# First row's q and k projection: contraction outermost, four token chunks at once, in four pairs of PSUM banks

**Trace summary.** The page is one execution under the profiler, slowest core; times in us unless marked ns, Lnnn a source line. Parts: engine busy times, 40 slices in busy tenths (PEclk is TensorE's granted clock), DMA queues, the critical chain, the costliest instruction groups (busy, mean ns, idle before and its releaser), DMA issues.

```text
span 1494.5 us, 19710 instructions
## 1 busy us (share of the span) xinstructions
PE 1426.4 (95%) x7360; PEld 1169.8 (78%) x7360; DVE 823.7 (55%) x1512; ACT 395.8 (26%) x676; POOL 238.3 (16%) x199
## 2 busy tenths in 40 slices
PE   6999999999999998665999999999999999999998
PEld 5888888888888887453888888888888888888886
DVE  4778787878787877959225234333253342432513
ACT  4413131323232323213222222222222222222221
POOL 4130303030302021435201101001010010010200
PEclk9999999999999999665999999999999999999999
DMA  6000202020201012747000102002010020020000
GB/s 238 24 6 1 84 0 84 1 83 7 77 13 71 19 60 82 186 105 187 29 1 26 42 0 67 0 0 67 0 39 28 0 67 0 0 67 0 28 1 29
DMA packets 40637, 67.95 MB, mean 45 GB/s; under 512 B 9184, under 2 KB 9312, under 8 KB 40448
## 3 DMA queue, kind: packets, MB, share of 16 engines
q1 hardware_dynamic: 40608, 67.56, 14.3%
HBM read 51.82 MB, written 15.73 MB: 45 GB/s over the span
## 4 chain that ended last, share of the span: by engine, by line
PE 53%; DVE 2%; issue 1%; DMA 0%; SPq 0%; ACT 0%; POOL 0%; POOLq 0%; DVEq 0%
PE pup L1003 8%; PE pup L1004 8%; PE pup L1005 8%; PE pdn L1003 8%; PE pdn L1004 8%; PE pdn L1005 8%; PE pxa L1024 2%; PE pxa L1054 1%; PE pxa L1016 1%; DVE w_new L232 1%; PE pxa L1044 0%; PE pxa L1045 0%; DMA mask_s<-in_mask 0%; DVE x_tok L1277 0%; PE pxa L1032 0%
## 5 line engine op out<-in xcount | busy, mean ns | idle before, releaser
L1192 DVE TENSOR_TENSOR hid_l<-hid,hid_h 128x512 fp32r<-128x512 f32 x128 | 95.0, 742 | 448.1 <-ACT hid_h L1152 447.9
L1151 ACT ACTIVATE hid<-pup,bup_s 128x512 f32<-128x512 f32 x128 | 88.2, 689 | 524.9 <-PE pup L1005 524.9
L1003 PE MATMUL pdn<-wd_h,hid_h 128*128 128x512 f32 x512 | 206.2, 403 | 0.0
L1003 PE MATMUL pup<-x_h,w_h 128*128 128x512 f32 x512 | 203.3, 397 | 0.0
L1004 PE MATMUL pup<-x_h,w_l 128*128 128x512 f32 x512 | 202.9, 396 | 0.0
L1005 PE MATMUL pup<-x_l,w_h 128*128 128x512 f32 x512 | 202.5, 395 | 0.0
L1004 PE MATMUL pdn<-wd_h,hid_l 128*128 128x512 f32 x512 | 202.3, 395 | 0.0
L1005 PE MATMUL pdn<-wd_l,hid_h 128*128 128x512 f32 x512 | 202.2, 395 | 0.0
L387 PE MATMUL acc<-w_h,x_h 128*128 128x512 f32 x256 | 105.0, 410 | 13.3 <-POOL x_l L849 10.0
L740 DVE RECIPROCAL sc_T<-sc_T 128x512 f32<-128x512 f32 x32 | 107.1, 3347 | 16.1 <-ACT sc_T L627 16.1
L1003 PEld LDWEIGHTS pup<-x_h,w_h 128*128 128x128 f32 x512 | 96.9, 189 | 22.9
(11 more groups left out here) (161 smaller groups left out, 2463.2 us busy)
## 6 DMA issues: line engine op xcount, KB each, us to landing
x_tok<-in_x SPq DMA_DIRECT2D x8, 1024.0 KB, 5.2
out<-z_out SPq DMA_DIRECT2D x30, 256.0 KB, 2.1
x_raw<-in_xT SPq DMA_DIRECT2D x7, 1024.0 KB, 7.0
x_scratch<-x_tok SPq DMA_DIRECT2D x7, 1024.0 KB, 4.4
x_tok<-x_scratch SPq DMA_DIRECT2D x7, 1024.0 KB, 5.5
x_raw<-in_qup SPq DMA_DIRECT2D x16, 256.0 KB, 4.8
qk_tok<-in_sup SPq DMA_DIRECT2D x32, 128.0 KB, 5.3
x2b<-in_qdn SPq DMA_DIRECT2D x16, 256.0 KB, 4.8
```

The lines of the kernel that those rows point to most:

```text
L1003: nc.tensor.matmul(dst, lh, rh, start=first, stop=False)
L1151: nc.scalar.activation(hid[:, f % 2, :], pup[f % 2][:, :], ACT.Relu, bias=bup_s[:, f:f + 1])
L1192: return nc.vector.tensor_tensor(dst, a, hi.bitcast(F32), ALU.subtract)
```

**Starting point.**

| what | value |
|---|---|
| time, median of 3 (lowest to highest) | 1493.79 us (1493.05 to 1494.45) |
| profiled execution: its time; its span | 1496.31 us; 1494.5 us |
| TensorE matmul busy | 1426.4 us (95%) |
| VectorE, ScalarE, GpSimd busy | 823.7 us (55%), 395.8 us (26%), 238.3 us (16%) |
| TensorE waiting for the rotation of `acc` (L704), 0 to 75 us | 2.1 us, once |
| TensorE waiting for the remainders of x (L849), 0 to 75 us | 10.0 us, 3 times, longest 9.2 |

**Task.**

```python
qkv = x @ wqkv.T
qkv = qkv.reshape(b, s, N_HEADS, 3 * HEAD_DIM).transpose(0, 2, 1, 3)
q, k, v = jnp.split(qkv, 3, axis=-1)
q, k = _xpos_rotary(q, k, s)
...
scores = jnp.einsum('bhid,bhjd->bhij', q, k) * decay
ret = jnp.einsum('bhij,bhjd->bhid', scores, v)
...
g = x @ wg.T
mish = g * jnp.tanh(jax.nn.softplus(g))
return mish * y @ wo.T
```

**Modification.** For row 0 alone, `project_qk_first` replaces the four calls of `project_qk`. It goes over the pieces k on the outside and, for each, over the three kinds of product, each for all four chunks and both of q and k; each kind waits only for its own rounded parts. The eight sums stand in eight PSUM banks: `pas`, `psc`, `pret` and `acc`, two of each. For the last piece the order is by chunk, so that the chunks end one after the other. The first gate product waits until chunk 0 has been read from `pas`. VectorE, for row 0, now forms the three weights' remainders first, then rotates all four chunks, and then finishes all four gates; before, these were interleaved. The other rows are unchanged.

```diff
-        pas = [pb(f"pas{i}", [P, 512]) for i in range(2)]
-        psc = [pb(f"psc{i}", [P, NC, P]) for i in range(2)]
-        pret = [pb(f"pret{i}", [P, 512]) for i in range(2)]
+        pas_b, psc_b, pret_b = pb("pas", [P, 2, 512]), pb("psc", [P, 2, NC, P]), pb("pret", [P, 2, 512])
+        pas, pret = [pas_b[:, i, :] for i in range(2)], [pret_b[:, i, :] for i in range(2)]
+        psc = [psc_b[:, i, :, :] for i in range(2)]
+
+        qk_first = [pas_b[:, :, :], psc_b[:, :, :, :].rearrange("p a c q -> p a (c q)"), pret_b[:, :, :], acc[:, :, :]]
...
+            def project_qk_first():
+
+                def term(k, c, n, rows, cols, start, stop):
+                    return nc.tensor.matmul(qk_first[c][:, n, :], rows[:, k, c * P:(c + 1) * P],
+                                            cols[:, k, n * D:(n + 1) * D], start=start, stop=stop)
+
+                for k in range(NK - 1):
+                    for ready, rows, cols in ((first_hi, x_h, wqk_h), (first_xlo, x_l, wqk_h), (first_lo, x_h, wqk_l)):
+                        pe.wait_ge(ready, k + 1)
+                        for c in range(NC):
+                            for n in range(2):
+                                term(k, c, n, rows, cols, k == 0 and ready is first_hi, False)
+                for ready in (first_hi, first_xlo, first_lo):
+                    pe.wait_ge(ready, NK)
+                for c in range(NC):
+                    for n in range(2):
+                        term(NK - 1, c, n, x_h, wqk_h, False, False)
+                        term(NK - 1, c, n, x_l, wqk_h, False, False)
+                        last = term(NK - 1, c, n, x_h, wqk_l, False, True)
+                    last.then_inc(qk_done, 1)
...
             def project_gate(b, p, bank):
                 if isinstance(b, int) and b == 0 and p == 0:
+                    pe.wait_ge(qk_read, 1)
                     pe.wait_ge(w_hi, 1)
                     pe.wait_ge(w_lo, 1)
...
                     if proj:
-                        project_qk(b + 1, p)
+                        if ret:
+                            project_qk(b + 1, p)
+                        elif p == 0:
+                            project_qk_first()
                         if not ret and p:
                             stage("G", p - 1)
...
-            def rotate(b, c):
+            def rotate(b, c, qk=acc[:, :, :]):
...
+                if not ret:
+                    for n in range(3):
+                        weight_lo(n)
+                    for c in range(NC):
+                        rotate(b + 1, c, qk_first[c])
                 for p in range(NP):
...
-                    if proj:
+                    if proj and ret:
                         rotate(b + 1, p)
-                        if not ret and p < 3:
-                            weight_lo(p)
-                        if not ret and p >= 2:
-                            finish_gate(b + 1, p - 2, link)
...
                 if proj:
-                    for p in range(1 if ret else 2, NP):
+                    for p in range(1 if ret else 0, NP):
                         finish_gate(b + 1, p, link)
```

More of the change, by code:

```diff
@@ L389, in split3 @@
                 return nc.tensor.matmul(dst, lh, rl, start=False, stop=last)
+            def project_qk_first():
[16 more added lines that the diff above has]
+                    last.then_inc(qk_done, 1)
             def project_qk(b, c):
-                first = isinstance(b, int) and b == 0 and c == 0
                 if c == 0:
-                    if not (isinstance(b, int) and b == 0):
-                        pe.wait_ge(s_read, (NC - 1) * b)
+                    pe.wait_ge(s_read, (NC - 1) * b)
                 else:
@@ L400, in project_qk @@
                 for n, k in order if c else sorted(order, key=lambda x: x[1]):
[L401 to L405, removed]
+                    if c == 0 and n == 0:
                         pe.wait_ge(xs_hi, NK * (b - 1) + k + 1)
@@ L691, in mask_scores @@
                                         causal.unsqueeze(1).to_broadcast([P, NC, P]), ALU.mult).then_inc(sc_read, 1)
-            def rotate(b, c):
+            def rotate(b, c, qk=acc[:, :, :]):
                 dve.wait_ge(qk_done, NC * b + c + 1)
                 wait(dve, rot_done, NC * b + c)
-                ps = acc[:, :, :].rearrange("p a (h d) -> p a h d", h=NH)
+                ps = qk.rearrange("p a (h d) -> p a h d", h=NH)
                 cs = cos[:, c, :].rearrange("p (a d) -> p a d", a=2).unsqueeze(2).to_broadcast([P, 2, NH, ROT])
```

**After the run.** The kernel needs nearly the same time, 0.39% less.

| | kernel before | changed kernel |
|---|---|---|
| median of 6 runs, same chip | 1494.37 us | 1488.31 us |
| lowest to highest | 1493.05 to 1494.58 | 1487.14 to 1488.63 |
| ratio, 95% interval | | 0.9961 (0.9949 to 0.9973) |
| profiled execution: time; span | 1496.31; 1494.5 us | 1487.14; 1485.4 us |

The change makes the kernel 6.06 us faster by the medians, 5.8 us (4.0 to 7.6) by the ratio and its interval. The two profiled spans lie 9.1 us apart: the profiled execution of before was a long one of its kernel and that of after a short one. Where the extra lies is shown with the experiments.

A forecast was written before the change was run, and what follows sets the result against it. TensorE was taken to set the pace up to row 1, apart from the start and a stall after chunk 0. Row 1 starting near 62.8 us instead of 69.45 gives a gain of 6.7 us: 1487.1 us, range 1484.8 to 1489.8.

The forecast's parts named there:

- The chain that became serial: Row 0's four rotations, VectorE and GpSimd sharing one buffer: 4.5 us each, ending near 45 us, TensorE waiting about 0.5 us.
- The way to no gain: Row 0's rotations: GpSimd additions take 3.2 us, not 1.3, the chain reaches about 53 us, TensorE stalls 9 us; about 1496.5 us.

**Why the prediction was right.**

The main cause: before, TensorE lost time in the first 25 us, waiting for row 0's data and for a rotation, and running slowly behind those waits; the change fills that time, row 1 starts 6.5 to 7.0 us earlier (two traces, both counted from the rounding of the first piece), and from there the kernel is the same to 0.03 us up to row 7. The measured gain is 6.06 us by the medians, ratio 0.9961 (0.9949 to 0.9973), and 0.9961 again in a second comparison. The prediction was 6.7 us, 1487.1 us; measured 1488.31 us.

**The lost time.** From the first matmul to row 1's first, TensorE took 60.20 us before (9.25 to 69.45) and 55.68 us after (6.37 to 62.05): 4.5 us less. The waits in that stretch sum to 4.09 us before (0.18, 0.59, 2.15, 1.17) and to 2.17 us after (0.63, 0.37, 1.17). The rest is mostly slow matmuls, 10 at the start and 9 behind the 2.15 us wait before, 9 at the start after (counting those that begin at least 0.34 us before the next); most cost 0.2 us more than a fast one (0.43 against 0.227 us between starts). The other 2.5 us of the 7.0 are the earlier first matmul. In the kernel before, the waits and the stretch behind the longest of them look like this in the timeline of TensorE:

```profile
12.32 0.77 PE L387 MATMUL acc<-w_h,x_h 128*128 128x512 f32 x1 [0.18 <-POOL x_l L849]
...
16.77 0.47 PE L387 MATMUL acc<-w_h,x_h 128*128 128x512 f32 x1 [0.59 <-POOL x_l L849]
...
18.00 0.40 PE L389 MATMUL acc<-w_l,x_h 128*128 128x512 f32 x1
20.55 0.59 PE L387 MATMUL acc<-w_h,x_h 128*128 128x512 f32 x1 [2.15 <-DVE qk_tok L704]
20.93 0.63 PE L388 MATMUL acc<-w_h,x_l 128*128 128x512 f32 x1
...
24.29 0.39 PE L387 MATMUL acc<-w_h,x_h 128*128 128x512 f32 x1
```

The busy times by stretch of the kernel before (after the stretch and its length: busy time and, in brackets, instructions of TensorE's matmuls, its weight loads, VectorE, ScalarE and GpSimd; then the granted TensorE clock, the DMA share and GB/s):

```profile
20.50:24.20 3.70, 3.65 (x9) 2.92 (x10) 2.19 (x1) 2.91 (x2) 3.46 (x2) 0.54 1.06 388
```

The same stretch of the changed kernel:

```profile
20.50:24.20 3.70, 3.70 (x18) 3.07 (x17) 2.97 (x3) 2.60 (x2) 0.00 (x0) 1.00 1.05 386
```

Behind the 2.15 us wait the granted clock is 0.54, close to the lower of its two levels, 1.2 of 2.4 GHz, and 9 matmuls fit into 3.7 us; with no wait it is 1.00 and 18 fit. The Trainium skill's page "TensorE: Matmul & The Clock Gate" (section "Wait — 56ns, not 53.3ns?") gives 426.7 ns between starts of 512 columns at the lower level, and the trace agrees with 0.43 us; for the upper level it gives 215.7 ns, and here 227 ns are measured.

**What each part brings.** With the four bank pairs and VectorE's new order but the chunks one after the other, the ratio to the kernel before was 0.9979 and 0.9977 in two comparisons: 3.1 to 3.4 us come from no longer waiting for the rotation and running slowly behind that wait. With the contraction outermost as well, but the start held until the remainders of the first piece were there, it was 0.9968 and 0.9972, 4.2 to 4.8 us. The whole change reaches 5.8 us. On one chip the three medians were 1491.82, 1490.82 and 1488.75 us, so the order with its early start adds 3.1 us to the banks, 2.4 us by the ratios. The traces agree: row 1 came 2.6 to 3.4 us later with the chunks one after the other than with the change. How this splits between the order and the early start, about 1 and 2 us by these medians, stays uncertain: the intervals overlap, and with the start held the number of slow matmuls was 14 in one execution and 10 in another, a difference of 0.8 us.

**The chain that became serial.** It was foreseen that rotations of 4.5 us each, behind weight remainders ending near 27 us, would end near 45 us and make TensorE wait about 0.5 us at the transposes, and that VectorE would then have no slack. Measured: steps of 4.55 us, remainders until 26.2 us, rotations until 44.4 us, a wait of 0.63 us (1.27 us in a second trace, where the last weight came later), and VectorE's idle time before the state copy gone from 7.00 us to none. Each of these came out within 0.8 us, partly because the first piece landed 0.4 us earlier than in the trace before. The change has thus used up all of VectorE's slack: row 1 now starts when VectorE's chain behind the last weight is done, and by these traces a still faster TensorE would only wait longer for it.

**The way to no gain** was real but did not occur. It needed GpSimd additions of 3.2 instead of 1.3 us. In the change VectorE's weight subtractions are over before the first rotation, and all four additions take 1.3 us. With VectorE's order alone put back, the additions beside weight subtractions took 3.16 to 3.27 us again, TensorE waited 1.92 us at a gate product and 5.12 us at the transposes, and the kernel took 1497.06 us, slightly slower than before (ratio 1.0012, 1.0003 to 1.0022). The forecast for slow additions was 1496.5 us. That this is close is in part luck: the forecast had one stall of 9 us from slow additions alone, while this order also puts a gate finishing ahead of the last rotation, and the two waits sum to 7.0 us. The Trainium skill's page "SBUF — State Buffer" (section "Who interferes with whom") says that a VectorE instruction with two inputs in SBUF contends with a GpSimd instruction that reads SBUF; the runs agree, since the addition beside a weight subtraction, which has two such inputs, takes 3.2 us, and beside the reciprocal, which has one, 1.26 us.

**What was off.** The measured time lies 1.2 us above the forecast. Of this 0.6 us are the kernel before, 1494.37 us beside the change where the prediction started from 1493.79; the other 0.6 us are the gain, 6.06 us by the medians where 6.7 was forecast, and the interval of the ratio holds both. The stretch from row 7's state copy to row 1's attention norm, with the change from retention to feed-forward in it, took between 288.4 and 290.6 us in eight traces with no regard to the kernel, so a difference of 0.6 us is not resolved. TensorE was ahead of its forecast: q and k were to end near 31 us and ended at 30.0, which brought no time, since row 1 waits for VectorE.

**What to carry to other kernels.**

While input arrives piece by piece, a sum over all outputs at once, in as many banks as are free, lets the matmul engine work on each piece as it lands; with one output at a time it has little work for each piece, waits between them, and still has most of the work to do when the last has come (here three of four chunks). Free banks pay only if what reads them keeps pace: look for the chain that the lost slack turns into the limit, here the rotations through a buffer shared by two engines, and put other work of those engines ahead of it or behind it, not between its steps. Before crediting a difference of a microsecond, cut two traces at marks common to both and see in which stretch it arises.

**What the runs showed of the hardware.**

- At the start of the kernel the matmuls begin 0.43 us apart, the spacing seen at a granted clock of 0.54, but the clock column says 1.00 there (6.3 to 9.9 us of the changed kernel). The first record of the clock in this trace begins at 10.2 us, where the spacing falls, and the column counts the time ahead of it as 1.00. The spacing of matmuls shows the slow start, that column does not:

```profile
6.30:9.90 3.60, 3.53 (x8) 2.81 (x9) 2.01 (x2) 2.11 (x4) 3.06 (x2) 1.00 1.00 387
```

- The changed kernel with its start held until the first remainders were there had 14 slow matmuls at its start in one execution and 10 in another; with the chunks one after the other it had 6 and 11. The Trainium skill's page "TensorE: Matmul & The Clock Gate" (section "What's actually happening") says that their number varies between runs of one kernel; the traces agree.
- A wait of 1.92 us left the granted clock at 0.99 (37 to 51 us of the kernel with VectorE's order as before), one of 2.15 us in the kernel before was followed by 0.54, and one of 5.12 us by 0.50 (51.6 to 56 us of the kernel with VectorE's order as before):

```profile
37.00:51.00 14.00, 8.51 (x36) 6.68 (x36) 11.86 (x12) 9.18 (x17) 7.99 (x6) 0.99 0.00 0
51.60:56.00 4.40, 4.37 (x15) 3.79 (x16) 4.37 (x3) 1.20 (x2) 0.00 (x0) 0.50 0.00 0
```
